# The output stage of an image in 16 units of 256 pixels on three PSUM banks, threaded into the next image's first macro

**Profile.** How to read it: one execution, slowest core, us unless ns; L and a number is a source line. 1 busy time by engine, 2 the same in 40 slices (tenths; PEclk the granted TensorE clock), 3 DMA queues, 4 the chain that set the end, 5 groups by cost and what they waited for, 6 DMA issues and landing times. The chain is left out here.

```text
span 4363.6 us, 86088 instructions
## 1 busy us (share of the span) xinstructions
PE 3875.4 (89%) x35313; PEld 3225.9 (74%) x35313; DVE 2960.7 (68%) x5872; ACT 2331.1 (53%) x4865; POOL 12.2 (0%) x21
## 2 busy tenths in 40 slices
PE   2699987999879998899988999889988999889988
PEld 1287866877668786787857877687776878769986
DVE  5577756777567775677757776577756777566656
ACT  0355545555555554555546554555545555455545
POOL 0000000000000000000000000000000000000000
PEclk8799988999889998899979999899989999899999
DMA  3343213332043320433205332053312422122211
GB/s 123 114 134 99 88 39 107 119 100 85 26 132 113 96 82 15 149 106 104 78 1 171 100 98 69 10 177 99 94 59 65 147 92 92 42 92 81 81 45 40
DMA packets 318651, 388.65 MB, mean 89 GB/s; under 512 B 20398, under 2 KB 251310, under 8 KB 317966
## 3 DMA queue, kind: packets, MB, share of 16 engines
q1 hardware_dynamic: 318250, 383.07, 27.8%
HBM read 314.11 MB, written 68.88 MB: 88 GB/s over the span
## 5 line engine op out<-in xcount | busy, mean ns | idle before, releaser
L1335 PE MATMUL bank<-work,wt 128*128 128x256 f16 x13824 | 1723.8, 272 | 40.4 <-DVE x L763 40.3
L1335 PEld LDWEIGHTS bank<-work,wt 128*128 128x128 f16 x13824 | 1325.5, 97 | 177.5 <-issue 37.9
L756 DVE TENSOR_TENSOR work<-bank,work 128x360 f16<-128x360 f32 (+1 forms) x1536 | 847.5, 552 | 366.6 <-ACT work L1060 358.3
L1060 ACT ACTIVATE work<-bank 128x360 f16<-128x360 f32 (+1 forms) x1536 | 747.7, 487 | 551.8 <-PE bank L1358 527.9
L1358 PE MATMUL bank<-work 128*128 128x180 f16 (+1 forms) x9216 | 1006.4, 247 | 11.8 <-issue 9.8
L1358 PEld LDWEIGHTS bank<-work 128*128 128x128 f16 x9216 | 785.7, 98 | 85.8 <-issue 57.8
L1046 ACT ACTIVATE work<-work 128x512 f16<-128x512 f32 (+1 forms) x640 | 375.9, 587 | 456.3 <-DVE work L733 456.3
L733 DVE SCALAR_TENSOR_TENSOR work<-work,bank 128x512 f32<-128x512 f32 (+1 forms) x640 | 402.3, 629 | 261.9 <-ACT work L1039 245.8
L1039 ACT ACTIVATE work<-bank,small 128x512 f32<-128x512 f32 (+1 forms) x640 | 409.4, 640 | 300.0 <-PE bank L1312 239.1
L741 DVE SCALAR_TENSOR_TENSOR work<-work 128x512 f16<-128x512 f32 (+1 forms) x640 | 406.8, 636 | 79.8 <-ACT work L1046 76.5
L1468 PE MATMUL bank<-wqkvt,work 128*128 128x384 f32 x1024 | 359.6, 508 | 3.0 <-ACT c L1139 3.0
(11 more groups left out here) (160 smaller groups left out, 3392.2 us busy)
## 6 DMA issues: line engine op xcount, KB each, us to landing
work<-xt_scratch SPq DMA_DIRECT2D x1536, 128.0 KB
work<-in_x_dram SPq DMA_DIRECT2D x64, 512.0 KB, 3.9
xt_scratch<-work SPq DMA_DIRECT2D x128, 256.0 KB, 3.6
x<-in_x_dram SPq DMA_DIRECT2D x64, 512.0 KB, 4.9
out_dram<-x SPq DMA_DIRECT2D x64, 512.0 KB, 3.1
work<-in_x_dram SPq DMA_DIRECT2D x48, 640.0 KB, 4.2
work<-in_x_dram SPq DMA_DIRECT2D x16, 576.0 KB, 5.2
x<-in_L_conv_w_conv_dram SPq DMA_DIRECT2D x1, 2304.0 KB, 11.1
```

Of the source, the lines that this page charges most:

```text
L756: nc.vector.tensor_tensor(lo, src, hi, ALU.subtract).then_inc(s("s_lo"), 1)
L1060: nc.scalar.activation(hi, src, ACT.Copy).then_inc(s("s_hi"), 1)
L1335: ins = mm(bank[BANK_O][:, oh * MP:(oh + 1) * MP].rearrange("p (u n) -> p u n", u=MB), wt[:, k * NH + half, a, oh * P:(oh + 1) * P], S[par ...
```

**Timings so far.**

| what | before |
|---|---|
| median of three runs | 4368.71 us |
| profiled execution, own time / span | 4365.41 / 4363.6 us |
| PE (TensorE) busy | 3875.4 us, 89% |
| DVE (VectorE) busy | 2960.7 us, 68% |
| ACT (ScalarE) busy | 2331.1 us, 53% |
| DMA | 388.65 MB, mean 89 GB/s |
| coefficients on DVE, L733 and L741, one of each | 629 ns, 636 ns |
| low part of a tile on DVE, L756 | 552 ns |
| sampling matmul L1358 on PE, six to a tile | 247 ns |

**Reference program.**

```python
out = jnp.einsum('bhde,bhdn->bhen', context, q)      # context is 4 heads of 32 x 32
o = jnp.einsum('oc,bchw->bohw', w_out, out) + b_out[None, :, None, None]
return _rms_norm(o, g2)                              # o / norm over channels * g2 * sqrt(256)
# ...
x = x + _L0_conv_ref(_gn(x), ...)
x = x + _L1_conv_ref(_gn(x), ...)
```

**Patch.** The output stage leaves `layer1`. It now has 16 units of 256 pixels (`UP`, `NU`), each with the product in one of banks 5 and 6 and the turned result in bank 7. The units of image i-1 run in `macros(i)`: four steps ahead of the first tile (`AHEAD`), and one step after each of the following 13 tiles. The last image's units run alone at the end. The output and load transfers are issued in the same places. The copied product has three buffers of 512 elements a partition. The next image's statistics start at tile 14 instead of tile 3 with a gap of 5 tiles instead of 6, and its chunks start at tile 58 instead of 54.

```diff
+UP = 256
+NU = HW // UP
+AHEAD = 4
-INLINE, ALONE = Plan(3, 6, 54, 16), Plan(0, 1, 14, 7)
+INLINE, ALONE = Plan(14, 5, 58, 16), Plan(0, 1, 14, 7)
...
+    BANK_U, BANK_T = (5, 6), 7
...
         def macros(i):                                # SyncE
...
+                if i > 0:
+                    for c in range(NC):
+                        if g == max(0, 2 * c + 3 - AHEAD):
+                            output(i - 1, i - 1, c)
+                        if g == max(0, 2 * c + 5 - AHEAD):
+                            sp.wait_ge(s(f"y_out{c}"), i * 16)
+                            load(i, c)
...
+        def output_step(i, n):                        # VectorE
+            if n < NU:
...
+                dve.wait_ge(s("o_sqrt"), at + 1 + 2)
+                ocn.inc(nc.vector.tensor_scalar(c1[:, 4, cs], c1[:, 3, cs], 1e-12 / float(C) ** 0.5, None, ALU.max))
+                ocn.wait()
+                ocn.inc(nc.vector.reciprocal(c1[:, 5, cs], c1[:, 4, cs]))
+                ocn.wait()
+                if n >= 2:
+                    dve.wait_ge(s("o_turned"), at - 1)
+                for t in range(2):
+                    ins = nc.vector.tensor_scalar(odiag[n % 2][:, t * P:(t + 1) * P], ident32[:, :],
+                                                  c1[:, 5, cs.start + t:cs.start + t + 1], None, ALU.mult)
+                ins.then_inc(s("odiag_ready"), 1)
+            if n >= 1:
+                m, at = n - 1, i * NU + n - 1
+                dve.wait_ge(s("o_turned"), at + 1)
+                for h in range(NH):
+                    v = x[:, h, m * UP:(m + 1) * UP]
+                    ins = nc.vector.scalar_tensor_tensor(v, bank[BANK_T][:, h * UP:(h + 1) * UP], g2[:, h:h + 1], v,
+                                                         ALU.mult, ALU.add)
+                ins.then_inc(s("y_ready"), 1)
...
         def macros(i):                                # VectorE; ScalarE and TensorE likewise
+            if i > 0:
+                for n in range(AHEAD):
+                    output_step(i - 1, n)
...
                 sampled_low(i * (NM * NJ) + g, par, j)
+                if i > 0 and AHEAD + g <= NU:
+                    output_step(i - 1, AHEAD + g)
...
+        def output_unit(i, n):                        # ScalarE
...
+            act.wait_ge(s("o_psum"), at + 1)
+            act.wait_ge(s("o_sqrt"), at - 2 + 1 + 2)
+            for t in range(2):
+                ins = nc.scalar.activation(sq[n % 2][:, t, 0:C], bank[BANK_U[n % 2]][:, t * C:(t + 1) * C], ACT.Square,
+                                           accum_out=c1[:, 6, cs.start + t:cs.start + t + 1])
+            ins.then_inc(s("o_squared"), 1)
+            act.wait_ge(s("o_squared"), at + 1)
+            nc.scalar.activation(c1[:, 3, cs], c1[:, 6, cs], ACT.Sqrt, scale=1.0 / C).then_inc(s("o_sqrt"), 1)
+            if n >= 3:
+                act.wait_ge(s("o_turned"), at - 2)
+            nc.scalar.activation(ow[n % 3], bank[BANK_U[n % 2]][:, :], ACT.Copy).then_inc(s("o_copied"), 1)
...
+        def output_step(i, n):                        # TensorE
+            if n < NU:
+                at = i * NU + n
+                pe.wait_ge(s("o_copied"), at - 2 + 1 + 2)
+                for t in range(2):
+                    ins = mm(bank[BANK_U[n % 2]][:, t * C:(t + 1) * C], q_soft[:, n * UP + t * P:n * UP + (t + 1) * P], m2,
+                             start=True, stop=True)
+                ins.then_inc(s("o_psum"), 1)
+            if n >= 1:
+                m, at = n - 1, i * NU + n - 1
+                pe.wait_ge(s("o_copied"), at + 1 + 2)
+                pe.wait_ge(s("odiag_ready"), at + 1)
+                pe.wait_ge(s("y_ready"), at + OPEN)
+                for h in range(NH):
+                    for t in range(2):
+                        ins = mm(bank[BANK_T][:, h * UP + t * P:h * UP + (t + 1) * P],
+                                 ow[m % 3][:, t * C + h * P:t * C + (h + 1) * P], odiag[m % 2][:, t * P:(t + 1) * P],
+                                 start=True, stop=True)
+                ins.then_inc(s("o_turned"), 1)
...
-            pe.wait_ge(s("o_copied"), i * NC + OPEN)
-            pe.wait_ge(s("y_ready"), max(0, i * NC - 1) + OPEN)
+            if i > 0:
+                for n in range(AHEAD):
+                    output_step(i - 1, n)
```

More of the change, by code:

```diff
@@ L226, in deform_attention @@
     q_soft = carve(17696, HW, f32)
-    an = [carve(at, 1024, f32).rearrange("p (h n) -> p h n", h=NH) for at in (21792, 22816, 25888)]
+    an = [carve(at, 1024, f32).rearrange("p (h n) -> p h n", h=NH) for at in (21792, 22816)]
     sq = [carve(23840 + 1024 * n, 1024, f32).rearrange("p (h n) -> p h n", h=NH) for n in range(2)]
@@ L232, in deform_attention @@
     ekx = [carve(26912 + 512 * n, 512, f32) for n in range(2)]
-    odiag = [carve(26912 + 512 * n, 512, f32) for n in range(2)]
+    odiag = [carve(26912 + UP * n, UP, f32) for n in range(2)]
+    ow = [carve(21792 + 512 * n, 512, f32) for n in range(3)]
     kmx = carve(27936, 512, f32)
@@ L266, in deform_attention @@
     OPENED = ["xt_out0", "xt_out1", "far_used", "y_ready", "r_done", "r_act", "r_read", "sq_ready0", "sq_ready1",
-              "ek_ready0", "ek_ready1", "x1_ready", "far_a", "a_lo", "o_copied", "sq_used0", "sq_used1", "ctx_done0", "ctx_done1", "far_s_lo"]
-    OPENED2 = ["hx_read", "a_full", "conv_done", "off_ready", "o_sqrt"]
+              "ek_ready0", "ek_ready1", "x1_ready", "far_a", "a_lo", "sq_used0", "sq_used1", "ctx_done0", "ctx_done1", "far_s_lo"]
+    OPENED2 = ["hx_read", "a_full", "conv_done", "off_ready", "o_sqrt", "o_copied"]
     OPENED_NS = ["s_lo"]
@@ L356, in front @@
             for c in range(NC):
-                if g == (0 if c < 2 else plan.stats + plan.gap * (c - 2) + 1):
+                if g == (max(0, plan.stats - 1) if c < 2 else plan.stats + plan.gap * (c - 2) + 1):
                     if c >= 2:
@@ L405, in _, with output @@
             load(0, c)
+        def output(i, image, c):
+            sp.wait_ge(s("y_ready"), i * NU + (c + 1) * (CH // UP) + OPEN)
+            if i is not image:
+                stand(sp)
+            sp.dma_start(out[image].rearrange("h p n -> p h n")[:, :, c * CH:(c + 1) * CH],
+                         x[:, :, c * CH:(c + 1) * CH]).then_inc(s(f"y_out{c}"), 16)
         def macros(i):
@@ L420, in macros @@
                     front(n, n, g, INLINE)
[L422 to L427, removed]
         for i in range(ni):
             macros(i)
[L431 to L436, removed]
+        for c in range(NC):
+            output(ni - 1, ni - 1, c)
         with sp.If(some_far(sp)):
@@ L769, in add_conv @@
             ins.then_inc(s("st1_ready"), 1)
+        O_STEPS = 2
+        def output_step(i, n):
+            if n < NU:
+                at = i * NU + n
+                cs = slice(2 * (n % 8), 2 * (n % 8) + 2)
+                ocn.at(at * O_STEPS)
+                dve.wait_ge(s("o_sqrt"), at + 1 + 2)
[17 more added lines that the diff above has]
+                ins.then_inc(s("y_ready"), 1)
         def macros(i):
             last = i == ni - 1
+            if i > 0:
+                for n in range(AHEAD):
+                    output_step(i - 1, n)
             for g in range(NM * NJ):
@@ L944, in layer1 @@
                                            ALU.add).then_inc(s("m2_ready"), 1)
[L946 to L971, removed]
         dve.wait_ge(s("zero_rows"), 16 * (ni + 1))
@@ L980, in _ @@
             layer1(i)
+        for n in range(NU + 1):
+            output_step(ni - 1, n)
         with dve.If(some_far(dve)):
@@ L986, in _ @@
                 layer1(i)
+                for n in range(NU + 1):
+                    output_step(i, n)
     @block.scalar
@@ L1060, in sampled_high @@
             nc.scalar.activation(hi, src, ACT.Copy).then_inc(s("s_hi"), 1)
+        def output_unit(i, n):
+            at = i * NU + n
+            cs = slice(2 * (n % 8), 2 * (n % 8) + 2)
+            act.wait_ge(s("o_psum"), at + 1)
[9 more added lines that the diff above has]
+            nc.scalar.activation(ow[n % 3], bank[BANK_U[n % 2]][:, :], ACT.Copy).then_inc(s("o_copied"), 1)
         def macros(i):
             last = i == ni - 1
+            if i > 0:
+                for n in range(AHEAD):
+                    output_unit(i - 1, n)
             for g in range(NM * NJ):
@@ L1075, in macros @@
                 sampled_high(i * (NM * NJ) + g, par, j)
+                if i > 0 and AHEAD + g < NU:
+                    output_unit(i - 1, AHEAD + g)
                 if not last:
@@ L1171, in layer1 @@
                     nc.scalar.activation(ek[u], ekx[u], ACT.Exp).then_inc(s(f"ek_ready{u}"), 1)
[L1173 to L1189, removed]
         front_alone(0)
@@ L1197, in _ @@
             layer1(i)
+        for n in range(NU):
+            output_unit(ni - 1, n)
         with act.If(some_far(act)):
@@ L1203, in _ @@
                 layer1(i)
+                for n in range(NU):
+                    output_unit(i, n)
     @block.tensor
```

(11 more changed lines are left out.)

**Outcome.** The edit hardly moved the run time (+0.17%).

The changed kernel takes 4371.38 us (median of 20 runs, 4365.18 to 4377.99), the kernel before 4363.08 us (20 runs, 4356.46 to 4376.6). The ratio is 1.0017 with a 95% interval of 1.0009 to 1.0025: 0.2% slower, which is no change by the half per cent of the forecast. The profiled execution has a span of 4368.7 us where 4363.6 was. (One correction to the description of the kernel before: layer 0 of an image is 16 macros of 256 pixels, of 12 tiles each, and not 8 of 512. The times told there are not touched by it.)

The account below looks back on a forecast made before the run. It took VectorE and TensorE, nearly full and waiting for each other in order, to bound the fused boundaries; 54 us saved over seven boundaries less 6 us lost in the last stage gave 48 us saved, 4321 us, range 4290 to 4350 us.

Parts of the forecast that it names:

- The fused stretch: Boundary between images, output stage plus next image's first macro: 51 us for 58.7, some 7.7 us saved at each of seven.
- the four steps ahead: Start of each boundary, output steps before the first macro's first tile: about 12 us with their start.
- twelve fused tiles: First macro's tiles with twelve output units: 33 us on VectorE, about 32 on TensorE, 37 to 38 us with mutual waits.
- the allowance for the statistics: At each boundary, in the second macro: late statistics of the next image may cost 1.5 us.
- The feared way to the other side: Boundaries: engine waits stretch fused tiles to about 4 us, TensorE's clock falls; kernel 4385 us; slower by over 0.5% had 0.05.
- the statistics start in the second macro, so that wait goes: First macro at boundaries: VectorE's 7.07 us wait for a statistics chunk, 54.0 us over the run, was to disappear.
- The last stage: Last image's output stage, run alone: about 2.2 us a unit where 1.76 was, 6 us lost.
- turning and adding would alternate: Last image's output stage: one bank for the turned result makes turning and adding alternate, about 2.2 us a unit.

**Why the prediction was wrong.**

The forecast was 4321 us, 48 us saved, and the change saved nothing. The main cause of that outcome is a wait that the change moved and didn't remove. VectorE waits for the chunk that the next image's first statistics read. Before, it did so in an image's first macro (5.1 to 7.6 us at six boundaries); after, in the second (6.7 to 8.7 us). With the first statistics taken six tiles later and the transfers issued where they were, the kernel took 4333.5 us, 0.67% less than before, and its span was 39.3 us shorter than the changed kernel's.

- The fused stretch was forecast rightly, or a little too long. I had put the four steps ahead at 12 us and twelve fused tiles at 37 to 38 us, 51 us for 58.7 with the allowance for the statistics. From the stage's first product to the second macro's first tile it took 46.8 us, where 58.7 was. The feared way to the other side, tiles of 4 us and a falling clock, didn't come: a tile took 2.9 us, and the granted clock was 1.00. With the wait out of the way (first statistics six tiles later) the six boundaries were 8.6 us shorter each than before, measured to the end of the second macro, where 7.7 us were forecast.
- The step that failed is "the statistics start in the second macro, so that wait goes", with "late statistics may cost 1.5 us". I had the cause in hand, a transfer behind outputs and loads, and then moved only its use in my sum. The diff also moves the issue from the first tile to tile 13, one tile before the use. There it stands behind a chain of output, landing and load on SyncE (4.7 and 5.1 us a landing), and takes 7.1 us itself among other transfers, at 320 GB/s on the mean. The second macro, from its first convolution to its end, grew from 18.6 us to 26.4 us on the mean of six. VectorE's wait is 7.7 us of that time; TensorE stood idle for 5.4 us, and its matmuls took 2.4 us longer at a clock of 0.82 to 0.93. From the making of the matrix `m2` to the second macro's first convolution six boundaries had gained 56 us in all (59.3 to 49.9 us each), and the longer second macros took 47 us of them back.
- The forecast had this wait at 54.0 us over the run and counted the same saving at seven boundaries. Only 37.3 us of it lay at boundaries, at six of them; the seventh prepares no next image, has no such wait and gained 2.2 us.
- The wait reaches TensorE although TensorE doesn't read the chunk. VectorE is in order, and the coefficients stand behind the statistics; at the first boundary, after 4.36 us of idle time ten convolution matmuls took 2.09 us for 1.25.
- The shift of the plan (the tiles at which the next image's statistics and chunks are placed) was not in the sum as a cost. It makes the later macros longer, 9.0 us over seven images, or 5.7 us with what layer 1 gives back. The kernel before with the new plan alone shows the same longer macros.
- The last stage was forecast as 6 us longer and was 10.5 us longer. A unit of 256 pixels took 2.48 us, not 2.2. Turning into two banks by turns brought it to 2.07 us; the remaining distance to 1.76 us is probably the smaller unit's, which no run showed alone. That turning and adding would alternate was right; the size of the term was not.
- What the fusion itself is worth, I first misread after the result. At the last boundary, where nothing is prepared, it gains 2.2 us, and I took that as all. But the kernel before with the new plan alone took 4359.7 us, ratio 0.9995: there TensorE waits 4.2 to 6.2 us at six boundaries for source tiles, whose last part lands 0.1 us before it starts. The fused kernel with the same plan, and its chunks issued at the same early tile, took 4341.2 us, 18 us less, in spite of its worse last stage; with later statistics it was 26 us less. Fusing spreads outputs and loads over a stretch in which TensorE has work. That is the gain that the late chunk hid.

Of the 46.8 us that the six second macros had grown, 32.5 us were idle time of TensorE and 14.3 us slower matmuls after it. With the statistics six tiles later all of it went; the span fell by 39.3 us and not by 46.8, since in that execution the stretches from `m2` to the second macro took 4.6 us longer over the six boundaries, and layer 1 some 4.5 us.

**What to carry to other kernels.**

When a change moves an instruction that waited for a transfer, follow both ends: where the transfer is issued, what stands before it in that queue, and how many tiles lie between issue and use. A wait goes only when this lead is longer than the landing under load, not when its user moves to another place: with a lead of 0.5 us and a landing of 7.1 us VectorE waited 6.65 us, with a lead of 10.5 us and a landing of 8.3 us it didn't wait. And a stage that runs alone at the end keeps its own needs: buffers cut to fit the fused place (one bank, halved units) cost 10.5 us there. Whether the whole units and four banks of before, with 40.1 us, could have been kept for it was not tried.

**What the runs showed of the hardware.**

- A chunk's landing depends on what is in flight: the page of the kernel after has 4.6 us as the median from issue to landing for these transfers (3.9 us before), and at the boundary it was 7.10 us, with the DMA engines 95% busy at 320 GB/s on the mean.
- Two kinds of transfer moved at two rates. Chunks, loads and outputs, in packets of 2 KB, ran at 400 GB/s (756 to 760 us in the kernel after); source tiles, in packets of 1 KB, at 193 GB/s (748 to 753 us in the kernel with the new plan alone). Both are about 200 packets a microsecond. That the packet's size sets the rate was not tested.
- A short stop of TensorE costs twice. After 5.88 us of standing still in the kernel with the new plan alone, the granted clock was 0.54 over the next 5 us and twelve sampling matmuls took 2.14 us, where the kernel before has 1.18 us.
- In the single-bank last stage turning and adding don't overlap: turning (1.13 us for eight matmuls), adding (0.87 us) and the time between one's end and the other's start (0.48 us in all) make 2.48 us a unit. The next unit's product (1.03 us) runs beside the adding.
